# Moving the gate's exponential behind the first expert, the first keys behind the first transpose of x, and loading activation tables with small activations

### Which function is being tuned?

```python
# cross attention, each layer
scores = jnp.einsum('bhqd,bhkd->bhqk', Q, K) / jnp.sqrt(D_K)
out = jnp.einsum('bhqk,bhkd->bhqd', softmax(scores), V)      # then @ Wo + bo

# experts of layers 0 and 1: act is gelu (layer 0) or relu (layer 1)
probs = softmax(t @ w_gate)
tw, ti = top_k(probs, 2)
tw = tw / sum(tw)
h = act(t @ w1[e] + b1[e]) @ w2[e] + b2[e]                    # every expert e
out = out + we[:, None] * h                                   # we: tw of the tokens that chose e

# experts of layer 3
logits = silu(xt @ rw1 + rb1) @ rw2 + rb2
w = softmax(where(mask_of_top_2, logits, -inf))
h = silu(xt @ we1 + be1)
y = xt + sum_e w[:, e] * (h @ we2 + be2)
```

### What does the change do?

1. In the `moe` phases the gate's exponential stands on ScalarE behind expert 0's four activations and no longer ahead of them. In layers 0 and 1 a small activation (16 columns) of the expert's function stands ahead of them.
2. In layer 3's `moe` TensorE computes `r1`, then `hidden(0)`, then the gate (before: `r1`, gate, `hidden(0)`); `r1` is written to bank 7 and no longer to bank 1.
3. Behind `hidden(0)` stand 3 dummy products, no longer 9.
4. At the start there are 18 products of ones, no longer 12; the first half of x's transpose comes next, then the first block of keys, then the rest of the transpose and the other two blocks. On VectorE the key blocks come behind the first queries.
5. A small exponential stands ahead of each layer's attention on ScalarE.

```diff
-        pe = ["r1"] * (n == 2) + ["gate", "h0"]
+        pe = ["r1", "h0", "gate"] if n == 2 else ["gate", "h0"]
...
-            for _ in range(12):
+            for _ in range(18):
                 mm(ps[:, BANK_PV, :].rearrange("p (h k) -> p h k", k=P), ones_b[:, :],
                    ones_b[:, :].unsqueeze(1).broadcast_to([P, 4, P]), start=True, stop=True)
+            pe.wait_ge(cst_in, 16)
             pe.wait_ge(kvw_in, 32)
-            for item in FIRST_ITEMS:
-                side(item)
-            pe.wait_ge(cst_in, 16)
...
                         if t % 2:
                             last.then_inc(pe_step, 1)
+                            if n == 0:
+                                for item in FIRST_ITEMS[0:1] if t == 1 else FIRST_ITEMS[1:]:
+                                    side(item)
...
-                    rT = yT
-                    if n == 2:
-                        mm(ps[:, 1, 0:TOK], rw1[:, :], yT[:, :], start=True, stop=True).then_inc(pe_step, 1)
-                        after(pe, "act", ph, "r1")
-                        rT = hbuf_T
-                    for t in range(NT):
-                        last = mm(ps[0:T, 5, t * E:(t + 1) * E], rT[:, t * T:(t + 1) * T], wg[:, n, :], start=True, stop=True)
-                    last.then_inc(pe_step, 1)
+                    def gate(rT):
+                        for t in range(NT):
+                            last = mm(ps[0:T, 5, t * E:(t + 1) * E], rT[:, t * T:(t + 1) * T], wg[:, n, :], start=True, stop=True)
+                        last.then_inc(pe_step, 1)
...
+                    if n == 2:
+                        mm(ps[:, 7, 0:TOK], rw1[:, :], yT[:, :], start=True, stop=True).then_inc(pe_step, 1)
+                    else:
+                        gate(yT)
                     hidden(0)
-                    keep_busy(9, 6)
+                    if n == 2:
+                        after(pe, "act", ph, "r1")
+                        gate(hbuf_T)
+                    keep_busy(3, 6)
...
             act.wait_ge(kvw_in, 32)
-            for item in FIRST_ITEMS:
-                side(item)
...
                             A(half, of, ACT.Copy).then_inc(act_step, 1)
+                        if n == 0:
+                            for item in FIRST_ITEMS[0:1] if part == 0 else FIRST_ITEMS[1:]:
+                                side(item)
...
+                    A(sumh[:, 0, 0:H], ones_b[:, 0:H], ACT.Exp)
                     attention(n)
...
-                        A(hbuf_T[:, :], ps[:, 1, 0:TOK], ACT.Silu, bias=rb1[:, 0:1]).then_inc(act_step, 1)
-                        after(act, "dve", ph, "gap")
-                        A(s1[:, 8, :], s1[:, 7, :], ACT.Exp).then_inc(act_step, 1)
+                        A(hbuf_T[:, :], ps[:, 7, 0:TOK], ACT.Silu, bias=rb1[:, 0:1]).then_inc(act_step, 1)
                     else:
-                        after(act, "dve", ph, "shift")
-                        A(sm[:, 2, 0:32], sm[:, 1, 0:32], ACT.Exp).then_inc(act_step, 1)
+                        A(sumh[:, 0, 0:H], ones_b[:, 0:H], func)
...
                         for c in range(FC):
                             A((big0, big1)[e % 2][:, c, :], ps[:, c, 0:TOK], func, bias=b1[:, n, e, c:c + 1])\
                                 .then_inc(act_step, 1)
+                        if e == 0 and n == 2:
+                            after(act, "dve", ph, "gap")
+                            A(s1[:, 8, :], s1[:, 7, :], ACT.Exp).then_inc(act_step, 1)
+                        elif e == 0:
+                            after(act, "dve", ph, "shift")
+                            A(sm[:, 2, 0:32], sm[:, 1, 0:32], ACT.Exp).then_inc(act_step, 1)
...
                     after(dve, "dve", ph, f"norm{NT - 1}")
-                    if n == 0:
-                        dve.wait_ge(kvw_in, 32)
-                        for item in FIRST_ITEMS:
-                            side(item)
...
                        bm16[:, :].unsqueeze(2).broadcast_to([P, H, S]), ALU.mult).then_inc(first_qn_done, 1)
+                    if n == 0:
+                        dve.wait_ge(kvw_in, 32)
+                        for item in FIRST_ITEMS:
+                            side(item)
                     queries(slice(S, TOK), 4, "qnf", "qn")
                     attention(n)
```

More of the change, by code:

```diff
@@ L276, in phase_steps @@
         for e in range(E):
-            act += [f"h{e}_{c}" for c in range(FC)] + ["w_copied"] * (e == W_TURN + 1)
+            act += [f"h{e}_{c}" for c in range(FC)] + ["exp"] * (e == 0) + ["w_copied"] * (e == W_TURN + 1)
         acc = []
@@ L281, in phase_steps @@
         return {"pe": pe + tiles(f"y{E - 1}_"),
-                "act": ["r1"] * (n == 2) + ["exp"] + act,
+                "act": ["r1"] * (n == 2) + act,
                 "dve": ["logits"] + softmax + TOP2 + weigh + ["base"] * (n != 1) + acc
```

### What did one profiled run look like?

One profiled execution on the slowest core, in us unless ns is written; L12 is line 12 of the kernel. 1 busy time (PEld: TensorE's weight loads), 2 busy tenths in 40 slices (PEclk: granted clock), 3 DMA queues, 4 the chain that ended last, 5 costly groups with the idle time before them and its releaser, 6 DMA issues.

```text
span 1118.0 us, 46181 instructions
## 1 busy us (share of the span) xinstructions
PE 1030.3 (92%) x20586; PEld 717.4 (64%) x20586; DVE 709.1 (63%) x1753; ACT 627.5 (56%) x846; POOL 206.3 (18%) x186
## 2 busy tenths in 40 slices
PE   7999999759989999998998899999989899999898
PEld 3577777536755666666675466666646467778576
DVE  7778775353177787772316777878386787777312
ACT  4667678233336666766232567667702467778442
POOL 2311120220022111121002643232010411210100
PEclk9999999869999999999998999999999999999999
DMA  5634336600231766778421267776510213331011
GB/s 175 186 92 101 102 96 145 147 1 24 88 82 49 164 159 155 163 162 188 111 78 76 60 142 164 164 163 157 143 41 1 86 41 104 93 93 46 3 57 46
DMA packets 45921, 115.98 MB, mean 104 GB/s; under 512 B 11071, under 2 KB 15260, under 8 KB 45596
## 3 DMA queue, kind: packets, MB, share of 16 engines
q1 hardware_dynamic: 45724, 113.04, 40.2%
HBM read 46.58 MB, written 0.23 MB: 42 GB/s over the span
## 4 chain that ended last, share of the span: by engine, by line
PE 75%; issue 9%; DVE 8%; ACT 5%; POOL 2%; DMA 0%; SPq 0%; POOLq 0%; DVEq 0%; ACTq 0%
PE ps L797 35%; PE ps L973 10%; PE ps L1120 8%; PE ps L956 7%; PE ps L1104 6%; DVE mx_part L1609 1%; PE ps L1075 1%; ACT probs L1235 1%; PE ps L932 1%; PE ps L789 1%; POOL rstd L686 1%; DVE big L1504 1%; PE ps L857 1%; ACT big L1243 1%; DVE klo L1566 1%
## 5 line engine op out<-in xcount | busy, mean ns | idle before, releaser
L1235 ACT ACTIVATE probs<-ps 125x896 f32<-125x896 f32 x384 | 348.5, 918 | 134.7 <-PE ps L797 76.6
L797 PE MATMUL ps<-khi,qn 128*32 128x500 f16 (+1 forms) x2880 | 267.3, 379 | 5.7 <-DVE mx_part L1605 2.1
L973 PE MATMUL ps<-probs,v_aug 125*18 125x112 f32 x6144 | 270.3, 259 | 2.4 <-issue 1.2
L1605 DVE CUSTOM_DVE_ANT_0 masked_scores<-ps,mask_q 112x500 bf16<-112x500 f32 x336 | 212.9, 676 | 67.4 <-PE ps L797 63.2
L1609 DVE TENSOR_REDUCE mx_part<-ps 128x1 f32<-128x500 f32 x294 | 185.0, 671 | 57.8 <-PE ps L797 57.7
L973 PEld LDWEIGHTS ps<-probs,v_aug 125*18 125x18 f32 x6144 | 172.7, 98 | 73.3 <-issue 37.1
L797 PEld LDWEIGHTS ps<-khi,qn 128*32 128x32 f16 (+1 forms) x2880 | 79.2, 94 | 70.1 <-DVE mx_part L1605 29.1
L797 PE MATMUL ps<-qb,kq 97*32 97x224 f16 x3072 | 113.4, 259 | 3.4 <-issue 2.9
L797 PE MATMUL ps<-kvw,ctxT 128*32 128x128 f32 (+1 forms) x3072 | 105.2, 274 | 7.8 <-ACT v_aug L1220 4.5
L797 PE MATMUL ps<-ctxT,kvw 128*32 128x500 f32 x768 | 100.7, 598 | 4.9 <-DMA ctxT<-in_ctxT 2.4
L956 PE MATMUL ps<-qb,kq 125*128 125x112 f16 x1536 | 95.3, 214 | 5.2 <-ACT probs L1235 3.3
(11 more groups left out here) (255 smaller groups left out, 1122.8 us busy)
## 6 DMA issues: line engine op xcount, KB each, us to landing
ctxT<-in_ctxT SPq DMA_DIRECT2D x32, 750.0 KB, 7.3
kq<-khi SPq DMA_DIRECT2D x128, 187.5 KB, 3.4
weights<-in_moe SPq DMA_DIRECT2D x24, 512.0 KB, 3.7
kq<-khi SPq DMA_DIRECT2D x128, 93.8 KB, 2.2
kq<-klo SPq DMA_DIRECT2D x64, 187.5 KB, 3.5
kq<-mask_q SPq DMA_DIRECT2D x32, 328.1 KB
kq<-klo SPq DMA_DIRECT2D x64, 93.8 KB, 2.4
xw<-in_xw SPq DMA_DIRECT2D x4, 448.0 KB, 4.3
```

Of the source, the lines that this page charges most:

```text
L797: last = mm(out_[m:m + n], weights_[:, m:m + n], moving, start=start, stop=stop)
L973: last = mm(ps[32 * j:32 * j + VW, BANK_PV, r * T:(r + 1) * T], v_aug[0:KK, g % 2, kt, t8, :], probs[0:KK, n % N_PROBS, t8 * T:(t8 + 1) * ...
L1235: A(probs[0:KK, n % N_PROBS, :].rearrange("p (a c) -> p a c", a=2), ps[0:KK, 2 * k:2 * k + 2, 0:448], ACT.Exp).then_inc(exp_done, 1)
L1605: V.tensor_tensor_reduce(out=masked_scores[:, i % 2, :], in0=ps[0:w, bk, 0:KP], in1=mask_q[:, g % 2, k * KP:(k + 1) * KP], scale=1.0, scal ...
```

### What were the times without the change?

| | |
|---|---|
| median of 3 launches | 1122.16 us (1118.84 to 1128.08) |
| the profiled execution's own time | 1119.8 us |
| its span | 1118.0 us |
| granted TensorE clock, mean | 0.975 |
| TensorE busy | 1030.3 us, 92% |
| VectorE busy | 709.1 us, 63% |
| ScalarE busy | 627.5 us, 56% |
| chain that ended last | PE 75%, issue 9%, DVE 8%, ACT 5%, POOL 2% |

### What did the forecast say?

TensorE was taken to bound the kernel (92% busy), with gains only at five entries of phases. The terms summed to 7.6 us, 0.7%, giving 1114.0 us, with 1108.5 to 1119.5 holding it 8 times in 10.

### Did it help?

About level: a run takes 0.38% less time than it did.

| | before | after |
|---|---|---|
| median of 20 launches | 1118.89 us (1113.79 to 1128.08) | 1114.60 us (1111.77 to 1121.64) |
| ratio of the times, 95% interval | | 0.9962 (0.9945 to 0.9978) |
| the profiled execution's span | 1118.0 us | 1111.3 us |
| granted TensorE clock, mean | 0.975 | 0.977 |

The change saves 4.3 us; the interval makes it 2.5 to 6.2 us. The pair of profiled executions is 6.7 us apart, more than the medians are.

The account below looks back on a forecast made before the run.

Parts of the forecast that it names:

- within 1%: Whole kernel: the time changes by no more than 1% either way; chance 0.76.
- Layer 3: Layer 3's expert entry: hidden(0) directly follows the first product, then gate and three dummies, removing TensorE's wait; 3.4 us saved.
- Layer 0: Layer 0's expert entry: the table load ahead of expert 0's activations moves into idle time; 1.3 us saved.
- Layer 1: Layer 1's expert entry: fewer dummies no longer hold TensorE past the first activation; 0.7 us saved.
- Exponential's table ahead of layer 1's attention: Ahead of layer 1's attention: the small exponential hides a table load, about half covered already; 0.4 us saved.
- The start: Kernel start: first transpose fills the idle before the keys, queries overlap key evictions; 1.8 us saved, between 1.1 and 2.4.
- The sum: Whole kernel: the local gains at five entries of phases add up to 7.6 us, 0.7%.
- The rival that would have made it slower: Late gate weights make accumulation hold down(1), down(2) in three layers, start's gain lost; near 1126 us; doubted, no chance given.

### Why was the prediction right on the time, and where its steps missed?

**The outcome.** Forecast were 1114.0 us (1108.5 to 1119.5) and "within 1%", a saving of 7.6 us from a median of 1122.16; measured were 1114.60 us and a ratio of 0.9962 (0.9945 to 0.9978). The time was met partly by luck: over 20 launches the kernel before takes 1118.89 us, 3.3 less than over the three known then, and the saving is 4.3 us, 3.3 less than forecast. The two errors cancel.

**The main cause** of the saving is layer 3's expert stage. TensorE no longer idles 2.06 us for the SiLU, nor stands behind a table load and nine dummies: the stage's entry, from the first transposed half of its input to the first expert's accumulation, took 17.32 us before and 13.09 after, 4.2 us less, and nothing comes behind it that could take that back. With this part undone and the rest of the change kept, the kernel took 1120.24 us, ratio 0.9995 (0.9974 to 1.0017); with this part alone it took 1110.94 us, ratio 0.992 (0.9888 to 0.9953). The rest of the change without this part thus moved the time by something between 2.9 us less and 1.9 us more. Step by step:

- *Layer 3, 3.4 us forecast from hidden(0) right behind the first product, the gate behind it and three dummies:* right in mechanism, too small. The sum added whole row durations (0.99, 3.25, 0.95, 0.6), but consecutive groups of products overlap by about 0.15 us: hidden(0) started 0.83 us behind the start of the first product, whose row says 0.99, and the dummies 0.71 us behind that of the gate, whose row says 0.86. The start of expert 1's hidden layer moved from 9.29 to 5.14 us behind the first product. The forecast also missed that the old idle can let the clock fall: of three traces with the old order two show it, with hidden(0) at 4.95 us and the stage's entry at 18.99, and one does not, with 17.32. In five traces with the new order it never fell inside the entry, which took 13.09 us in four and 14.23 in the one with nine dummies put back.
- *Layer 0, 1.3 us forecast from the hidden table load:* 1.28 us (entry 14.40 to 13.93, the rest of the stage 46.84 to 46.03), and the two added table loads indeed lay under the next products. But with nine dummies put back 0.58 of it was lost, so the hidden load alone gives 0.70 and the rest needs the shorter row of dummies, which the forecast did not count here.
- *Layer 1, 0.7 us forecast from the shorter row of dummies:* 0.59 us (13.53 to 12.94); with nine dummies put back it was 13.54.
- *Exponential's table ahead of layer 1's attention, 0.4 us forecast:* about 0.5. That attention's first exponential started 1.06 us behind the start of its scores before (339.58 - 338.52) and 0.59 after (336.52 - 335.93).
- *The start, 1.8 us forecast, 1.1 to 2.4, from the first transpose moved ahead of the keys:* mis-sized, since the clock was taken for a bound and not for a case. The first exponential came 3.41 us earlier, 31.38 and not 34.79, outside the range. Of that the order gives about 1.3 us: another trace with the old start, that of the kernel with layer 3's part alone, had no half clock and its first exponential at 32.64 us, against 31.27 to 31.73 in five traces with the new start. Of the other 2.15 us (34.79 - 32.64), 0.44 is the keys' context, which landed later in the trace before (its products start at 8.08 and not at 7.64), and 1.70 is the half clock (the same 24 products took 4.42 us and not 2.72), which two of three traces with the old start had and none of five with the new one. Whether the six added products of ones have a part in that is not settled: with 12 of them the exponential came at 31.28 us, in one trace.
- *The sum, 7.6 us:* the step that failed. It took every local gain to reach the end. The local gains of the pair of traces add up to 10.0 us, and the launches show 4.3 (2.5 to 6.2). The start's part alone gave ratio 1.0003 (0.9979 to 1.0027), at most 2.3 us of gain, and the whole change without its start 0.9965 (0.9942 to 0.9988), next to 0.9962 with it. Layer 0's and 1's gains are in every trace of a kernel that has them and not in the total of the kernel with layer 3's part undone, whose interval leaves at most 2.9 us for the start and both layers together, where their forecast terms made 4.2.
- *The rival that would have made it slower, gate weights that come late and an accumulation that then holds TensorE:* did not happen. In layer 0 the first accumulation started 0.92 us behind the end of its products (268.11 against 267.19), where before it was 0.12, and the second was back at 0.10. The products never waited for it.

**Where the early gains went.** The attention between the touched places takes another time in each execution: layer 1's eight batches 186.8 to 191.6 us over eight traces of kernels in which that code is the same, layer 2's 180.0 to 184.3. Somewhat over half of that spread is TensorE stopping inside a group of like products, with no semaphore to wait for. The sum of such stops over 0.3 us in layer 1's attention was 3.9 us in the trace that took 186.8, 4.4 at 187.4 (the kernel before), 5.9 at 189.3 (the kernel after), 6.1 at 190.5 and 6.5 at 191.6; in layer 2's it was nothing at 180.0 and 2.7 us at 184.3. One such stop in the trace after, TensorE's timeline:

```profile
403.27 0.38 PE L797 MATMUL ps<-khi,qn 128*32 128x500 f16 x2
404.73 0.59 PE L797 MATMUL ps<-khi,qn 128*32 128x500 f16 x6 [1.08 <-issue]
```

and the DMA view of the same trace from 401.6 to 403.2 us (queue and kind: packets, MB, share of the engines):

```profile
q1 hardware_dynamic: 65, 0.32, 86.8%
q8 instruction: 1, 0.02, 5.5%
```

The nine such stops over 0.7 us in the trace after each ended 1.3 to 1.6 us after a packet of the instruction queues had ended, and so did 61 of the 66 in all eight traces; a moment taken at random lies that far behind such a packet in 7% of cases. That fits a TensorE that waits for its instructions while the data's transfers fill the DMA engines (86.8% here), and it is argued, not shown: no run took that load away. In the pair of profiles layer 1's attention took 1.9 us more after than before, with 1.5 us more of stops.

The other part is clock. At layer 1's queries the trace after was granted 0.83 of the clock over 10 us, the trace before 1.00, which turned a gain of 0.5 us there into a loss of 1.1. Windows view of the kernel after (the granted clock stands behind the five engines):

```profile
312.00:322.00 10.00, 8.43 (x50) 2.90 (x52) 6.72 (x17) 1.55 (x4) 1.37 (x2) 0.83 0.84 225
```

The same stretch of the kernel before:

```profile
316.00:326.00 10.00, 8.43 (x61) 3.15 (x63) 8.27 (x20) 1.98 (x4) 1.37 (x2) 1.00 0.85 216
```

Six of eight traces show it: with the new start and the old one, with three dummies and nine, with layer 0's experts changed and unchanged. So none of these alone is its condition. But the two traces without it, of the kernel before and of the one with layer 3's part alone, are those of the only two kernels in which both the start and layer 0's experts are as before. The change may thus bring it on, at 1.7 us each time, an estimate (half of 3.4 us), and the kernel with layer 3's part alone, which has neither it nor the early gains, has the lowest ratio of all, 0.992, though the intervals of others overlap with its own. Open too is whether the earlier start calls for more stops: in the five traces with the new start they sum to 4.0 to 6.8 us between layer 0's first exponential and the self attention, in the three with the old one to 3.8 to 4.2. Chance alone would leave a gain in the median, so some of what was lost must hang on the change; these two are candidates, and one trace of each kernel is too little to settle it.

### What carries over to other kernels?

Where an engine idles for a chain over another engine (product, table load, activation, product), put the next independent work into the gap, and price it by starts, not by whole durations. In a long kernel whose middle varies by several us from run to run, a gain ahead of such a stretch can be taken back in it; here only the gain behind the last one was seen in the total. Measure each place in its own stage as well as in the total: here the gains of layers 0 and 1 were the same, to 0.01 us, in every trace with the same number of dummies, and still not visible in the time.

### What did the runs show of the hardware that was not expected?

- An idle of 2.06 to 2.42 us on TensorE was sometimes followed by 3.4 us at 1.2 GHz and sometimes not (layer 3's old entry: two of three traces; the old start: two of three, the third with an idle of 1.29 us). What TensorE did before it differed at the start: the twelve products of ones ahead of the idle had taken 4.61 and 4.87 us where the clock fell, and 5.30 where it did not. Each such stretch cost 1.7 us, and an unlucky one undoes a gain of that size elsewhere.
- A change of ScalarE's table cost 1.29 us from the start of the load to the start of the activation, with no drain visible between the last activation of the old table and the load (261.89 directly behind expert 0's fourth activation, 259.67 + 2.21 = 261.88).
- TensorE stopped for up to 2.2 us in the middle of a group of products that waits for no semaphore, 3.9 to 6.5 us in layer 1's attention alone. 61 of 66 such stops over 0.7 us ended 1.3 to 1.6 us behind the end of a packet of the instruction queues.
